# Causal attention on eight cores: the maxima's mask moved to VectorE, the maxima turned as one block, the outputs turned by DMA

**Profile.** One profiled execution on the slowest core, in us unless ns is written; L12 is line 12 of the kernel. 1 busy time (PEld: TensorE's weight loads), 2 busy tenths in 40 slices (PEclk: granted clock), 3 DMA queues, 4 the chain that ended last, 5 costly groups with the idle time before them and its releaser, 6 DMA issues.

```text
span 2464.3 us, 58546 instructions; the slowest of 8 cores (2453.3 to 2464.3 us)
## 1 busy us (share of the span) xinstructions
PE 2233.0 (91%) x20136; PEld 1376.4 (56%) x20488; DVE 1273.4 (52%) x2584; ACT 1158.2 (47%) x2049; POOL 229.8 (9%) x928
## 2 busy tenths in 40 slices
PE   4599999969999999999999999999989999998785
PEld 2256653426666666666666666666644444444342
DVE  0011125577777777777777777777502111113465
ACT  0021225637777777777777777776600000005554
POOL 1000015420000000000000000000001110000000
PEclk8799999979999999999999999999999999998898
DMA  9998884010000000000000000000066665562023
GB/s 154 167 152 136 135 130 69 1 19 2 2 2 2 2 2 2 2 2 2 2 2 3 2 2 3 2 2 2 2 120 144 132 146 119 110 126 45 35 103 137
DMA packets 31525, 137.30 MB, mean 56 GB/s; under 512 B 3600, under 2 KB 7952, under 8 KB 21264
## 3 DMA queue, kind: packets, MB, share of 16 engines
q0 software_dynamic: 17168, 99.76, 24.4%
q1 hardware_dynamic: 14080, 33.78, 3.9%
HBM read 216.50 MB, written 16.78 MB: 95 GB/s over the span
## 4 chain that ended last, share of the span: by engine, by line
PE 84%; DVE 6%; issue 4%; DMA 3%; ACT 2%; another core or an unknown queue 1%; DVEq 0%; POOLq 0%; POOL 0%; ACTq 0%
PE psE L713 17%; PE s L586 11%; PE pv L605 10%; PE s L553 7%; PE s L569 5%; PE psK L474 5%; PE wk L519 5%; PE psO L488 5%; PE psC L654 5%; PE psY L781 3%; PE wk L510 2%; DVE pm L1092 2%; PE psZ L755 2%; PE s L552 2%; DMA x<-x_r 2%
## 5 line engine op out<-in xcount | busy, mean ns | idle before, releaser
L1092 DVE TENSOR_REDUCE pm<-s 128x1 f32<-128x512 f32 x1152 | 788.6, 688 | 222.6 <-PE s L553 213.0
L915 ACT ACTIVATE P<-s 128x512 bf16<-128x512 f32 x1152 | 613.1, 597 | 170.9 <-PE s L586 154.9
L605 PE MATMUL pv<-Vx,P 128*128 128x129 bf16 x4608 | 448.7, 220 | 8.6 <-POOL P L443 0.3
L713 PE MATMUL psE<-wo,Q 128*128 128x512 bf16 x2007 | 441.7, 380 | 7.5 <-DMA wo<-wo_r 4.4
L605 PEld LDWEIGHTS pv<-Vx,P 128*128 128x128 bf16 x4608 | 333.7, 97 | 109.9 <-issue 1.0
L586 PE MATMUL s<-Q,K 128*128 128x128 bf16 (+3 forms) x4608 | 374.0, 215 | 3.3
L553 PE MATMUL s<-K,Q 128*128 128x512 bf16 x933 | 357.5, 384 | 8.2 <-DVE pm L1092 6.1
L586 PEld LDWEIGHTS s<-Q,K 128*128 128x128 bf16 x4608 | 288.6, 97 | 121.2 <-issue 66.3
L713 PEld LDWEIGHTS psE<-wo,Q 128*128 128x128 bf16 x2048 | 200.6, 98 | 248.3 <-issue 8.2
L1043 DVE TENSOR_TENSOR x<-psE,xres 128x512 bf16<-128x512 f32 x64 | 44.3, 692 | 366.0 <-PE psE L713 365.9
L905 ACT CAST Vx<-wk 128x512 bf16<-128x512 f32 x256 | 150.1, 586 | 146.5 <-PE wk L519 145.1
(11 more groups left out here) (125 smaller groups left out, 2032.1 us busy)
## 6 DMA issues: line engine op xcount, KB each, us to landing
x<-x_r POOLq DMA_DIRECT2D x32, 1024.0 KB, 24.4
wo<-wo_r POOLq DMA_DIRECT2D x32, 1024.0 KB, 8.6
xres<-x_own SPq DMA_DIRECT2D x16, 1024.0 KB, 9.9
out<-x SPq DMA_DIRECT2D x32, 512.0 KB, 3.0
wqa<-wqa_r POOLq DMA_DIRECT2D x4, 2048.0 KB, 79.0
wqb<-wqb_r POOLq DMA_DIRECT2D x4, 2048.0 KB, 24.4
A<-A_r POOLq DMA_DIRECT2D x32, 128.0 KB, 9.0
B<-B_r POOLq DMA_DIRECT2D x4, 1024.0 KB, 17.6
```

What stands on the lines that cost most here:

```text
L605: mm = pe.matmul(out, v["P"][n % RING][:, b * 128:(b + 1) * 128], v["Vx"][h % 2][:, kb * VSTRIDE:kb * VSTRIDE + 129], start=(kb == 0), sto ...
L713: mm = pe.matmul(p[f"psE{t}"][:], v["Q"][:, h * 1024 + t * 128:h * 1024 + t * 128 + 128], v["wo"][k % 3][:, j * 512:(j + 1) * 512], start= ...
L915: act.activation(v["P"][n % RING], v["p"][f"s2_{n % 3}"][:], AF.Exp, scale=SOFTMAX_SCALE).then_inc(s["ex"], 1)
L1092: dve.reduce_max(pm[:, t * 8 + g:t * 8 + g + 1], v["p"][f"s1_{n % 2}"][:], axis=AX).then_inc(s["mx"], 1)
```

**Starting point.**

| | before |
|---|---|
| time, median of 3 runs | 2467.56 us (2465.27 to 2468.69) |
| span of the profiled execution | 2464.3 us on the slowest core, cores 2453.3 to 2464.3 |
| TensorE busy | 2233.0 us (91%) |
| VectorE busy | 1273.4 us (52%) |
| ScalarE busy | 1158.2 us (47%) |
| GpSimd busy | 229.8 us (9%) |
| mean granted TensorE clock | 0.970 on the slowest core |

**Computes.**

```python
q_full = jnp.concatenate([q_nope, q_pe], axis=-1)
k_full = jnp.concatenate([k_nope, jnp.broadcast_to(k_pe[:, :, None, :], (B, S, H, ROPE))], axis=-1)
scores = jnp.einsum('bqhd,bkhd->bhqk', q_full, k_full) * softmax_scale
causal = jnp.tril(jnp.ones((S, S), dtype=bool))
scores = jnp.where(causal[None, None], scores, jnp.finfo(scores.dtype).min)
attn = jax.nn.softmax(scores, axis=-1)
out = jnp.einsum('bhqk,bkhd->bqhd', attn, v).reshape(B, S, H * VD)
return out @ wo.T
...
x = _layernorm(x + _L0_attn_ref(x, ...), axis=-1)
x = _layernorm(x + _L0_ffn_ref(x, ...), axis=-1)
```

**Patch.** Four things change in attention. The mask of the diagonal block is no longer put into the PSUM bank by an identity matmul; VectorE adds it and takes the maximum in one operation (tensor_tensor_reduce), with a scratch output. The maxima of four tiles are laid out in one 128x128 block and turned by one transpose, one copy of 128 columns brings them out, and the matmul that shifts the scores reads 8 rows, of which a selection matrix picks the tile's two. The outputs are turned by a transposing DMA from SyncE's queue, two per head, from att_tm straight into Q. The units stand at other slots, and the last head's tail is 6 slots rather than 12. In the other scores the two edge-mask matmuls become one of 4 blocks of 32 columns.

```diff
@@ -120,6 +120,10 @@
     cos, sin = _yarn_cos_sin(S)
     ident16 = np.eye(128, dtype=BF)
     rot = _rot_mat()
+    pick = np.zeros((4, 32, 4, 128), dtype=np.float32)
+    for t in range(4):
+        pick[:, 2 * t:2 * t + 2, t] = 1.0
+    pick = pick.reshape(128, 512).astype(BF)
     cvec = np.zeros((128, 8), dtype=np.float32)
     cvec[:, 0] = SOFTMAX_SCALE
     cvec[:, 1] = -0.5
@@ -228,9 +232,10 @@
     v["Vx"] = [m("Vx0", 192 * KB + 256, 8448), m("Vx1", 176 * KB, 8448)]
     v["P"] = [m(f"P{i}", (40 + i if i < 8 else 10 + i) * KB, KB) for i in range(RING)]
     v["att_tm"] = m("att_tm", 4 * KB, 2 * KB)
-    v["mt"] = m("mt", 6 * KB, 2 * KB)
-    v["mrow"] = m("mrow", 200 * KB + 512, 2 * KB)
-    v["wsh"] = m("wsh", 202 * KB + 512, 256)
+    v["mt"] = [m(f"mt{q}", 6 * KB + 256 * q, 256) for q in range(2)]
+    v["mrow"] = [m(f"mrow{q}", 200 * KB + 512 + 256 * q, 256) for q in range(2)]
+    v["pick"] = m("pick_sb", 202 * KB + 512, 1 * KB)
+    v["masked"] = m("masked", 16 * KB, 1 * KB)
     v["pm"] = [m(f"pm{i}", 3 * KB + 256 * i, 256, F32) for i in range(2)]
     v["negm"] = [m(f"negm{i}", 3 * KB + 512 + 32 * i, 32, F32) for i in range(2)]
     v["rcp"] = m("rcp", 3 * KB + 576, 32, F32)
@@ -299,10 +304,10 @@
 
 FIN_AT = [[(d, t) for d in (1, 0) for t in range(NT) if LAST[t] + LAG == i + NS * d] for i in range(NS)]
 
-UNIT_AT = {1: "k", 3: "m1", 4: "k", 7: "v", 9: "a1", 10: "v", 13: "k", 15: "m0", 16: "v", 19: "v",
-           21: "a0", 22: "v", 25: "k", 28: "v", 31: "v", 34: "v"}
+UNIT_AT = {1: "k", 3: "m1", 5: "k", 7: "v", 10: "v", 13: "v", 15: "m0", 17: "v", 19: "v", 22: "k",
+           25: "v", 28: "k", 31: "v", 34: "v"}
 STEP = 3
-TAIL = 12
+TAIL = 6
 
 
 def work_units():
@@ -368,6 +369,13 @@
     stage_end(sp, s, 1)
 
     sp.dma_start(v["amask_t"], d["amask_t"]).then_inc(s["nm"], 16)
+    sp.dma_start(v["pick"], d["pick"]).then_inc(s["nm"], 16)
+    for n in range(2 * H):
+        sp.wait_ge(s["fin"], 4 * n + 4)
+        sp.dma_start_transpose(v["Q"][:, n * 512:(n + 1) * 512].rearrange("p (t q) -> p t q", q=128),
+                               v["att_tm"][:, n % 2 * 512:n % 2 * 512 + 512]).then_inc(s[f"at{n % 2}"], 16)
+    for q in range(2):
+        sp.wait_ge(s[f"at{q}"], 16 * H)
     stage_end(sp, s, 2)
     for oc in range(8):
         for half in range(2):
@@ -499,10 +507,8 @@
         pe.wait_ge(s["k_ev"], 2 * before[1] + 2)
     elif before and before[0] == "v":
         pe.wait_ge(s["v_ev"], before[1] + 1)
-    elif before and before[0] == "m":
+    elif before:
         pe.wait_ge(s["mr_ev"], before[1] + 1)
-    elif before:
-        pe.wait_ge(s["at_ev"], before[1] + 1)
     if kind == "k":
 
         pair, b = n // 8, n % 8
@@ -521,22 +527,10 @@
                                v["wkvb"][c][:, 2048 + h * 128:2048 + h * 128 + 128],
                                start=(c == 0), stop=(c == 1))
         mm.then_inc(s["v_mm"], 1)
-    elif kind == "m":
+    else:
 
         pe.wait_ge(s["m_lo"], n + 1)
-        for k in range(4):
-            o = (4 * (n % 2) + k) * 128
-            mm = pe.transpose(wk[:].bitcast(BF16)[:, k * 128:(k + 1) * 128],
-                              v["mt"][:, o:o + 128], v["idn16"])
-        mm.then_inc(s["mr_mm"], 1)
-    else:
-
-        pe.wait_ge(s["fin"], 4 * n + 4)
-        for k in range(4):
-            o = (4 * (n % 2) + k) * 128
-            mm = pe.transpose(wk[:].bitcast(BF16)[:, k * 128:(k + 1) * 128],
-                              v["att_tm"][:, o:o + 128], v["idn16"])
-        mm.then_inc(s["at_mm"], 1)
+        pe.transpose(wk[:].bitcast(BF16)[:, 0:128], v["mt"][n % 2], v["idn16"]).then_inc(s["mr_mm"], 1)
 
 
 def pe_maxima(pe, v, s, h, u):
@@ -547,11 +541,8 @@
         pe.wait_ge(s["mx"], n - 1)
     if g == t:
         pe.wait_ge(s["k_ev"], 2 * (8 * (h // 2) + t + 1))
-    bank = v["p"][f"s1_{n % 2}"][:]
-    if g == t:
-        pe.matmul(bank, v["idn16"], v["amask"], start=True, stop=False)
-    pe.matmul(bank, v["Q"][:, h * 1024 + t * 128:h * 1024 + t * 128 + 128],
-              v["K"][h % 6][:, g * 512:(g + 1) * 512], start=(g < t), stop=True).then_inc(s["s1"], 1)
+    pe.matmul(v["p"][f"s1_{n % 2}"][:], v["Q"][:, h * 1024 + t * 128:h * 1024 + t * 128 + 128],
+              v["K"][h % 6][:, g * 512:(g + 1) * 512], start=True, stop=True).then_inc(s["s1"], 1)
 
 
 def pe_shift(pe, v, s, h, i):
@@ -565,9 +556,10 @@
     if t == 4:
         pe.wait_ge(s["mr_ev"], 2 * h + 2)
     r = n % STEP * 32
-    m = v["mrow"][r:r + 2, t * 128:(t + 1) * 128]
-    pe.matmul(v["p"][f"s2_{n % 3}"][:].rearrange("p (b q) -> p b q", q=128), v["wsh"][r:r + 2, :],
-              m.rearrange("p q -> p () q").broadcast_to((2, 4, 128)), start=True, stop=False,
+    m = v["mrow"][t // 4][r:r + 8, :]
+    pe.matmul(v["p"][f"s2_{n % 3}"][:].rearrange("p (b q) -> p b q", q=128),
+              v["pick"][r:r + 8, t % 4 * 128:(t % 4 + 1) * 128],
+              m.rearrange("p q -> p () q").broadcast_to((8, 4, 128)), start=True, stop=False,
               tile_position=(r, 0))
 
 
@@ -577,9 +569,9 @@
     n = h * NS + i
     bank = v["p"][f"s2_{n % 3}"]
     if g == t:
-        pe.matmul(bank[:, 0:480].rearrange("p (b w) -> p b w", w=160)[:, :, 0:32], v["idn16"],
-                  v["amask_t"][:, 0:96], start=False, stop=False)
-        pe.matmul(bank[:, 480:512], v["idn16"], v["amask_t"][:, 96:128], start=False, stop=False)
+        edge = bank[:, 0:512]
+        edge = bass.AP(tensor=edge.tensor, offset=edge.offset, ap=[edge.ap[0], [160, 4], [1, 32]])
+        pe.matmul(edge, v["idn16"], v["amask_t"].rearrange("p (b w) -> p b w", w=32), start=False, stop=False)
     for b in range(4):
         kb = 4 * g + b
         o = 32 * b if g == t else 0
@@ -1089,7 +1081,12 @@
     dve.wait_ge(s["s1"], n + 1)
     if u == 0 and h >= 1:
         dve.wait_ge(s["m_red"], 2 * h)
-    dve.reduce_max(pm[:, t * 8 + g:t * 8 + g + 1], v["p"][f"s1_{n % 2}"][:], axis=AX).then_inc(s["mx"], 1)
+    top = pm[:, t * 8 + g:t * 8 + g + 1]
+    if g == t:
+        dve.tensor_tensor_reduce(v["masked"], v["p"][f"s1_{n % 2}"][:], v["amask"], 1.0, -3.0e38,
+                                 op0=ALU.add, op1=ALU.max, accum_out=top).then_inc(s["mx"], 1)
+    else:
+        dve.reduce_max(top, v["p"][f"s1_{n % 2}"][:], axis=AX).then_inc(s["mx"], 1)
     if u == LAST[3] or u == LAST[7]:
         q = t // 4
         n2 = 2 * h + q
@@ -1100,8 +1097,8 @@
         dve.wait_ge(s["m_red"], n2 + 1)
         if n2 >= 2:
             dve.wait_ge(s["mr_mm"], n2 - 1)
-        parts = v["mt"].rearrange("p (t k w) -> p t k w", k=4, w=32)[:, four]
-        whole = negm[:, four].rearrange("p t -> p t ()").broadcast_to((128, 4, 4))
+        parts = v["mt"][q].rearrange("p (r t w) -> p r t w", t=16, w=2)[:, :, 0:4]
+        whole = negm[:, four].rearrange("p t -> p () t").broadcast_to((128, 4, 4))
         dve.tensor_copy(parts[:, :, :, 0], whole).then_inc(s["m_hi"], 1)
         dve.wait_ge(s["m_hi"], n2 + 1)
         dve.tensor_tensor(parts[:, :, :, 1], whole, parts[:, :, :, 0], op=ALU.subtract).then_inc(s["m_lo"], 1)
@@ -1109,15 +1106,9 @@
 
 def dve_turned(dve, v, s, unit):
 
-    kind, n, _ = unit
-    wk = v["p"]["wk"][:].bitcast(BF16)[:, 0:512]
-    if kind == "m":
-        q = n % 2
-        dve.wait_ge(s["mr_mm"], n + 1)
-        dve.tensor_copy(v["mrow"][:, q * 512:(q + 1) * 512], wk).then_inc(s["mr_ev"], 1)
-    else:
-        dve.wait_ge(s["at_mm"], n + 1)
-        dve.tensor_copy(v["Q"][:, n * 512:(n + 1) * 512], wk).then_inc(s["at_ev"], 1)
+    n = unit[1]
+    dve.wait_ge(s["mr_mm"], n + 1)
+    dve.tensor_copy(v["mrow"][n % 2], v["p"]["wk"][:].bitcast(BF16)[:, 0:128]).then_inc(s["mr_ev"], 1)
 
 
 def dve_tile_out(dve, v, s, h, t):
@@ -1127,8 +1118,8 @@
     dve.wait_ge(s["pv"], h * NS + LAST[t] + 1)
     dve.reciprocal(v["rcp"][:, t:t + 1], pv[:, 128:129]).then_inc(s["fin_rcp"], 1)
     dve.wait_ge(s["fin_rcp"], n + 1)
-    if n >= NT:
-        dve.wait_ge(s["at_mm"], n // 4 - 1)
+    if h >= 1:
+        dve.wait_ge(s[f"at{t // 4}"], 16 * h)
     dve.tensor_scalar(v["att_tm"][:, t * 128:(t + 1) * 128], pv[:, 0:128], v["rcp"][:, t:t + 1], None,
                       op0=ALU.mult).then_inc(s["fin"], 1)
```

More of the change, by code:

```diff
@@ L132, in prepare_inputs @@
         lnw_q=lnw_q, lnw_kv=lnw_kv,
-        ident16=ident16, rot=rot, cvec=cvec,
+        ident16=ident16, rot=rot, cvec=cvec, pick=pick,
     )
@@ L284 @@
 q_mm q_pe q_cp q_a q_rope q_rot q_ready
-kinit_d kinit_k kinit_p k_mm k_ev v_mm v_ev s1 mx m_red m_hi m_lo mr_mm mr_ev s2 ex clear nm pv fin_rcp fin at_mm at_ev
+kinit_d kinit_k kinit_p k_mm k_ev v_mm v_ev s1 mx m_red m_hi m_lo mr_mm mr_ev s2 ex clear nm pv fin_rcp fin at0 at1
 e_mm e_ev e_st e_ag e_mv e_ln e_rstd e_nb n1
@@ L330, in work_units @@
                 order.append(((h, i), "m", 2 * h + 1))
[L331 to L334, removed]
     at = {}
@@ L682, in pe_program @@
     pe.wait_ge(s["kinit_p"], 4)
-    pe.wait_ge(s["nm"], 16)
+    pe.wait_ge(s["nm"], 32)
     for h in range(H + 1):
@@ L1019, in dve_program @@
```

(9 more changed lines are left out.)

**After the run.** Faster: a run takes 4.7% less time than it did.

| | before | after |
|---|---|---|
| time | 2466.85 us (4 runs, 2465.27 to 2468.69) | 2350.1 us (2 runs, 2349.06 and 2351.05) |
| ratio after / before | | 0.9528, 95% interval 0.9509 to 0.9547 |
| span of the profiled execution | 2464.3 us | 2349.5 us (cores 2345.1 to 2349.5) |
| TensorE busy | 2233.0 us (91%) | 2178.6 us (93%) |
| VectorE busy | 1273.4 us (52%) | 1233.7 us (53%) |

Two further runs of the changed kernel took 2498.24 and 2669.83 us; in both of them the cores of one die had a lower granted clock (0.88 to 0.89 and 0.80 to 0.81), and such runs are left out of every comparison here. The change gains 4.7%, or 116.8 us; the interval of the ratio leaves about 5 us of room either way.

What follows compares the result with a forecast made beforehand. The prediction took TensorE to bound attention and summed 80 (columns) + 15 (work-bank waits) - 12 (waiting for VectorE) - 3 (last DMA) = 80 us, so 2467.6 becomes about 2387 us, range 2350 to 2430.

Steps and rivals of the forecast that it cites:

- TensorE sets the pace: Attention stage: TensorE is busy 283.75 of 300 us, VectorE 226.78, ScalarE 216.59, so work leaving TensorE's queue shortens the time.
- the columns that leave it are worth 80 us: Attention, TensorE: 5,888 matmul columns fewer per head (masks and turns), 2.5 us, or 80 us over 32 heads.
- The second edge-mask matmul of each diagonal: Attention diagonals, TensorE: removing this matmul was said to add little; no size given.
- The waits for the work bank: Attention: TensorE no longer waits for 425 ns output copies into Q, 31.1 us in 28 heads; some moves, 15 us counted.
- The combined add and maximum takes 0.75 us: VectorE, attention diagonals: mask add with running maximum expected near 0.75 us each, eight per head.
- VectorE's total hardly moves: VectorE, attention: eight maxima per head gain an add, while two 425 ns copies leave and two shrink.
- an operation that makes two passes and takes 1.4 us: Rival, VectorE at diagonals: 5.7 us more work per head, TensorE waits, about 2510 us; chance of slower 0.09.
- TensorE was to lose 12 us by waiting for VectorE near the diagonals: First slots of a head: diagonals lie close together and, with two score banks, TensorE sometimes waits; 12 us taken off.
- The last transposing DMA was to cost 3 us: End of attention: this DMA stands before the projection; 3 us taken off the gain.
- the other 63 of these DMAs would have room: Attention, output turns: all transposing DMAs but the last have over ten slots of room.

**Why the gain was larger than forecast.**

The forecast was a gain of 80 us, and 116.8 us were measured. Direction and mechanism held; one term of the sum was much too small, and the time fell inside the range only at its edge.

**TensorE sets the pace, and the columns that leave it are worth 80 us: nearly so, 79.** The forecast took 5,888 columns per head at 0.219 us for 512; with all matmuls recorded the price is 0.214. Each part alone gained its columns and its waits, less what TensorE then loses by waiting for VectorE: the outputs' turns by DMA 44 us (13.7 of columns), the maxima as one block 23 us (10.3), the mask on VectorE 45 us (54.8). The three add up to 112 us, the whole change measured 116.8.

**The second edge-mask matmul of each diagonal was to add little: about 4 us.** None of the three parts contains it. From the start of the first edge-mask matmul to the start of the score matmul behind it the trace has 75.3 ns before and 60.1 ns after, the mean of all 256 diagonals, which makes 3.9 us. That is most of what the three parts leave open; it was not measured by a run of its own.

**The waits for the work bank (the one PSUM bank that the units of other work share) were put at 15 us; this step failed, they are 49.** It had two faults. It looked at one releaser, the copy of the outputs into Q (31.1 us in 28 heads), and left out the copy of the turned maxima (another 11.7 us in the same stretch). And it supposed that half of the waits would only move to other units' copies. In the kernel after, the key and value units wait 0.0 us for the bank, against 49.4 us in the kernel before. The run that settles it kept every instruction of the kernel before and moved four units by one slot, so that none stood one slot behind a turn: waits 35 us less, time 37 us less. The copies of the other units, which ScalarE makes, did not take the waits over; that ScalarE had room for them (busy 217 of 300 us before, 234 after) is the likely reason. The turn's copy stood in VectorE's queue behind a 688 ns maximum and, at worst, the three small operations on the maxima. It was where the copy stood, as much as its 425 ns, that cost TensorE up to 1.2 us at a time.

**The combined add and maximum takes 0.75 us and VectorE's total hardly moves: right.** It took 689 ns, and 83 ns more for reading the accumulator, mostly overlapped; VectorE's busy time fell from 1273 to 1234 us. What could have made the change a loss, an operation that makes two passes and takes 1.4 us, did not come.

**TensorE was to lose 12 us by waiting for VectorE near the diagonals: right in kind and near in size, not in its cause alone.** With the mask moved to VectorE and nothing else, the gain fell 10 us short of the columns, give or take 4; with the mask put back on TensorE in the changed kernel, the time rose by 39 us rather than 55, 16 us short, give or take 6. TensorE's idle time ahead of the matmuls that make scores for the maxima rose from 1.3 to 11.3 us over attention, and about half of that rise, 4.4 us, is there with the mask still on TensorE. That VectorE's late release of the score banks is the whole of the loss was argued from the gaps ahead of that matmul's weight load, not isolated.

**The last transposing DMA was to cost 3 us: 1.25 us.** It lasts 2.4 us but replaces transposes, a copy and their handover. That the other 63 of these DMAs would have room held: no half of the buffer is written again sooner than fifteen slots later.

TensorE's share of attention, from shortly after its start to shortly before its end, first of the kernel before, then of the kernel after, each on a core with all its matmul records (length of the stretch, then TensorE's busy time and matmuls):

```profile
570.00:1780.00 1210.00, 1159.87 (x14449) 828.03 (x14446) 904.91 (x1885) 863.07 (x1575) 80.73 (x741) 1.00 0.01 2
```

```profile
570.00:1660.00 1090.00, 1077.84 (x13406) 775.20 (x13402) 862.25 (x2054) 843.45 (x1562) 79.95 (x735) 1.00 0.05 10
```

TensorE's idle time falls from 50.1 to 12.2 us, by 38: 48 us of waits for the work bank are gone, and 10 us of waits for the maxima have come. So the sum is 78.7 + 3.9 + 38 - 1.25 = 119 us, where 116.8 were measured, within the room of 5 us that the interval leaves. The match does not prove each term: a matmul is recorded as 0.38 us long and adds 0.214, so that idle time understates the waits of both kinds.

**The main cause of the outcome:** TensorE has 79 us less to do in a stage where it sets the pace, and it has stopped waiting for the single work bank behind VectorE's copies, 49 us; the second of these was the part that the forecast missed. The new unit slots are not a cause: with the old ones the changed kernel took 2350.0 to 2350.8 us.

**What to carry to other kernels.**

Where several kinds of work share one buffer, add up every wait for that buffer, whoever releases it, before pricing the removal of one user, and do not suppose that the waits move on to the next user: here those of the units went from 49 us to none, and what came back, 10 us, stood at another buffer, the score banks that VectorE clears. A unit that another engine has to clear belongs a slot further from the next one than its own length suggests, as what already stands in that engine's queue counts too: here one slot for four units was worth 37 us with no instruction changed. Moving work from the engine that sets the pace to one at 76% pays, but not in full where the two take turns on two buffers: 39 to 45 us of 55.

**What the runs showed of the hardware.**

An add of a PSUM operand and a maximum over 512 columns in one VectorE operation take 689 ns, as long as the maximum alone; the accumulator's read adds an instruction of 83 ns that starts about 70 ns before the first ends (1000.41 against 1000.48 us in the timeline). A transposing DMA of 128x512 in 16 bits, from SBUF to SBUF, took 1.17 us at its queue and landed in 2.4 us, medians of 64 (the longest landed in 4.4 us), beside a TensorE that was 99% busy. A matmul of 8 rows and 512 columns took 383 to 385 ns in the trace, one of 2 rows 384.
